# Attention scores with bias written to a buffer of their own instead of into P

### What does this kernel compute?

```python
y = _cond_layer_norm(x, cond, s1_w[i], s1_b[i], b1_w[i], b1_b[i])
y = _sparse_attention(y, src, dst, wq[i], bq[i], wk[i], bk[i], wv[i], bv[i], wo[i], bo[i])
x = x + y
y = _cond_layer_norm(x, cond, s2_w[i], s2_b[i], b2_w[i], b2_b[i])
y = jax.nn.relu(y @ m_w1[i] + m_b1[i]) @ m_w2[i] + m_b2[i]
x = x + y
...
scores = jnp.einsum('ehd,ehd->eh', q[src], k[dst])
ex = jnp.exp(scores - smax[src])
denom = jax.ops.segment_sum(ex, src, num_segments=N)
attn = ex / denom[src]
out = jax.ops.segment_sum(attn[:, :, None] * v[dst], src, num_segments=N)
```

### What was edited?

A buffer SB of 125 x 1250 fp32 is laid over lnw and the start of bvb (the value bias). `score_max` writes to SB and the exponential reads SB and writes P; that `score_max` waits for the exponential of the unit before instead of for the turns of unit U - 2. In each layer units 0, 1 and 3 of the first chunk and units 6 and 7 of the last keep to P. Since SB overwrites lnw, the weights of the second norm are loaded after the exponential of unit 5 of the last chunk, behind a new memset of lnw on POOL, and are split after that; before, they were loaded before the chunk loop. Tile lnS changes places with lnw. The semaphore `lnz` is new. The tests for units past the last chunk go: the calls that used them are never made with such a unit.

```diff
@@ -107,9 +107,12 @@
         wa_raw = place("wa_raw", [128, 3, KD, D], F32, r_kv)
         wmS = place("wmS", [128, 2, 2, KD, D], F32R, r_kv + 4 * 3 * KD * D)
         hT = place("hT", [128, 2, KD, W], F32R, r_kv + 4 * 7 * KD * D)
+        lnS = sb("lnS", [KC, 2, D], F32R)
+        r_sb = at[0]
         lnw = sb("lnw", [KC, 2, D])
-        lnS = sb("lnS", [KC, 2, D], F32R)
         bvb = sb("bvb", [T, D])
+        SB = place("SB", [T, N], F32, r_sb)
+        assert r_sb + 4 * N <= at[0]
         r_yT2 = at[0]
         bob = sb("bob", [T, D])
         b2b = sb("b2b", [T, D])
@@ -376,9 +379,6 @@
                         sp.wait_ge(s[f"bst_out{i}"], NT * 16)
                     load_o(l)
                     load_m(l)
-                sp.wait_ge(s["lnS"], 2 * l + 1)
-                settled(sp)
-                load_ln(l, s2_w, s2_b, b2_w, b2_b)
                 with sp.Fori(0, NC - 1) as g:
                     G = l * NC + g
                     sp.wait_ge(s["qg"], AHEAD + H * (G + 1))
@@ -386,6 +386,9 @@
                     for u in range(2):
                         sp.wait_ge(s["ttr"], AHEAD + (UNITS * G + UNITS - 1 + u))
                         load_bias(g + 1, u)
+                sp.wait_ge(s["lnz"], l + 1)
+                settled(sp)
+                load_ln(l, s2_w, s2_b, b2_w, b2_b)
                 sp.wait_ge(s["ttr"], AHEAD + UNITS * NC * (l + 1))
                 settled(sp)
                 load_w(m2r[:, :, :], lay(m_w2, l), "ldM2")
@@ -587,6 +590,9 @@
                         q_head(l, g_ + 1, h)
                     attn_bias(l, g_)
                 attn_bias(l, NC - 1)
+                pool.wait_ge(s["exp"], UNITS * NC * (l + 1) - 2)
+                settled(pool)
+                g.memset(lnw[:, :, :], 0.0).then_inc(s["lnz"], 1)
                 split_ln(2 * l + 1)
                 cond_chunk(2 * NC * l + NC, 0)
                 mlp_bias(l, 0)
@@ -764,11 +770,10 @@
                 act.wait_ge(s["ldM2"], 16 * (l + 1))
                 sc.activation(wmS[:, 1, 0], m2r[:, :, :], ACT.Copy).then_inc(s["wm_hi"], 1)
 
-            def exp_unit(U, u):
+            def exp_unit(U, u, own=True):
                 act.wait_ge(s["ttr"], AHEAD + U + 1)
-                if u is not None:
-                    sc.activation(P[:, u, :], P[:, u, :], ACT.Exp, bias=nmx[:, u:u + 1], scale=-1.0,
-                                  accum_out=den[:, u:u + 1]).then_inc(s["exp"], 1)
+                sc.activation(P[:, u, :], SB[:, :] if own else P[:, u, :], ACT.Exp, bias=nmx[:, u:u + 1], scale=-1.0,
+                              accum_out=den[:, u:u + 1]).then_inc(s["exp"], 1)
 
             def turn_out(U, h, u):
                 for i, (a, b) in enumerate(PIECES):
@@ -782,16 +787,16 @@
 
             def unit(G, k, last):
                 turn_out(UNITS * G + k, k // 2, k % 2)
-                if k + 2 < UNITS or not last:
-                    exp_unit(UNITS * G + k + 2, k % 2)
+                exp_unit(UNITS * G + k + 2, k % 2, not (last and k == 4))
 
             def attn_begin(U):
 
-                exp_unit(U, 0)
-                for k in range(2):
-                    turn_out(U + k, 0, k)
-                    exp_unit(U + k + 1, 1 - k)
-                exp_unit(U + 3, 1)
+                exp_unit(U, 0, False)
+                turn_out(U, 0, 0)
+                exp_unit(U + 1, 1, False)
+                turn_out(U + 1, 0, 1)
+                exp_unit(U + 2, 0)
+                exp_unit(U + 3, 1, False)
 
             def attn_first(G):
                 unit(G, 0, False)
@@ -807,13 +812,13 @@
             def attn_end(G, norm):
                 U = UNITS * G
                 for k in range(2, 5):
-                    unit(G, k, False)
+                    unit(G, k, True)
                     if k % 2:
                         attn_out(G, k // 2 - 1)
                 turn_out(U + 5, 2, 1)
                 attn_out(G, 1)
                 turn_out(U + 6, 3, 0)
-                exp_unit(U + 7, 1)
+                exp_unit(U + 7, 1, False)
                 rsqrt0(norm)
                 attn_out(G, 2)
                 turn_out(U + 7, 3, 1)
@@ -1134,13 +1139,15 @@
                 dve.wait_ge(s["v_e"], AHEAD + 2 * (l * NC + n) - 1 + u)
                 v.tensor_tensor(ztmp[:, u, :], ps_q[0:T, u, :], bvb[:, :], ALU.add).then_inc(s["vt"], 1)
 
-            def score_max(G, U, u, first):
+            def score_max(G, U, u, first=False, own=True):
                 dve.wait_ge(s["S"], U + 1)
                 dve.wait_ge(s[f"st{u}"], 32 * (G + 1))
-                if not first:
+                if own:
+                    dve.wait_ge(s["exp"], U)
+                elif not first:
                     dve.wait_ge(s["Tp"], AHEAD + (3 * (U - 1)))
                 settled(dve)
-                v.tensor_tensor_reduce(out=P[:, u, :], in0=ps_S, in1=bt[:, u, :], scale=-1.0, scalar=FLOOR,
+                v.tensor_tensor_reduce(out=SB[:, :] if own else P[:, u, :], in0=ps_S, in1=bt[:, u, :], scale=-1.0, scalar=FLOOR,
                                        op0=ALU.add, op1=ALU.min, accum_out=nmx[:, u:u + 1]).then_inc(s["ttr"], 1)
 
             def normalise(U, u):
@@ -1184,11 +1191,9 @@
 
             def unit(G, k, last):
                 n = k + 2
-                if n < UNITS or not last:
-                    score_max(G + n // UNITS, UNITS * G + n, n % 2, False)
+                score_max(G + n // UNITS, UNITS * G + n, n % 2, False, not (last and k == 4))
                 turn_low(UNITS * G + k, k // 2, k % 2)
-                if n < UNITS or not last:
-                    normalise(UNITS * G + n, n % 2)
+                normalise(UNITS * G + n, n % 2)
 
             def attn_first(l, g_):
                 for k in range(2):
@@ -1207,11 +1212,11 @@
                 G = l * NC + NC - 1
                 U = UNITS * G
                 for k in range(2, 5):
-                    unit(G, k, False)
+                    unit(G, k, True)
                     if k % 2:
                         out_low(G, k // 2 - 1)
                 turn_low(U + 5, 2, 1)
-                score_max(G, U + 7, 1, False)
+                score_max(G, U + 7, 1, False, False)
                 dve.wait_ge(s["zB"], AHEAD + 2 * NC * l + 2)
                 front_stats(f2, 0)
                 out_low(G, 1)
@@ -1272,19 +1277,19 @@
                 k_out(l, NC - 1)
                 U = UNITS * NC * l
                 v_out(l, NC - 1, 0)
-                score_max(l * NC, U, 0, True)
+                score_max(l * NC, U, 0, True, False)
                 v_out(l, NC - 1, 1)
                 if first:
                     edge_bias(NT - 2)
                 normalise(U, 0)
-                score_max(l * NC, U + 1, 1, True)
+                score_max(l * NC, U + 1, 1, True, False)
                 if first:
                     edge_bias(NT - 1)
                 turn_low(U, 0, 0)
                 normalise(U + 1, 1)
-                score_max(l * NC, U + 2, 0, False)
+                score_max(l * NC, U + 2, 0)
                 turn_low(U + 1, 0, 1)
-                score_max(l * NC, U + 3, 1, False)
+                score_max(l * NC, U + 3, 1, False, False)
                 normalise(U + 2, 0)
                 normalise(U + 3, 1)
                 with dve.Fori(0, NC - 1) as g_:
```

More of the change, by code:

```diff
@@ L242, in build @@
                      "ldA ldLN ldO ldM ldM2 woh woS oTh q_mm q_e k_mm k_e v_mm v_e "
-                     "zb zm S ttr exp dmx rden P Tp Te PV oT wo_mm zB st0 st1 qg qgh q_st q_ld khi vt vhi Thi wa_hi wa wm_hi wmS yThi hhi hraw ldG "
+                     "lnz zb zm S ttr exp dmx rden P Tp Te PV oT wo_mm zB st0 st1 qg qgh q_st q_ld khi vt vhi Thi wa_hi wa wm_hi wmS yThi hhi hraw ldG "
                      "h_mm h_e o_mm zC ldB "
```

### What does the profiler show before the change?

How to read it: one execution, slowest core, us unless ns; L and a number is a source line. 1 busy time by engine, 2 the same in 40 slices (tenths; PEclk the granted TensorE clock), 3 DMA queues, 4 the chain that set the end, 5 groups by cost and what they waited for, 6 DMA issues and landing times. The chain is left out here.

```text
span 2000.8 us, 33572 instructions
## 1 busy us (share of the span) xinstructions
PE 1916.7 (96%) x11664; PEld 1571.6 (79%) x11664; DVE 1368.3 (68%) x2830; ACT 789.4 (39%) x1527; POOL 458.3 (23%) x521
## 2 busy tenths in 40 slices
PE   6989999999999999999999999999999999899999
PEld 3446878988889888888998898889988888765543
DVE  7887668888865588878647888885488787640111
ACT  1332455555432355554224555542255554330000
POOL 1000333121332421304324112152231122500000
PEclk9999999999999999999999999999999999999999
DMA  4113462111200112011102110301121106120001
GB/s 134 43 46 73 134 191 60 36 48 37 91 32 32 51 49 58 25 48 68 43 22 80 42 36 25 115 1 42 47 61 36 35 25 167 29 51 1 0 21 31
DMA packets 50719, 108.36 MB, mean 54 GB/s; under 512 B 18143, under 2 KB 18195, under 8 KB 50608
## 3 DMA queue, kind: packets, MB, share of 16 engines
q1 hardware_dynamic: 50608, 106.87, 18.2%
HBM read 83.60 MB, written 23.25 MB: 53 GB/s over the span
## 5 line engine op out<-in xcount | busy, mean ns | idle before, releaser
L1490 PE MATMUL ps<-kT,qg 128*125 128x512 f32 (+1 forms) x1440 | 313.6, 362 | 14.2 <-DVE nmx L1143 11.5
L1490 PE MATMUL ps<-PT,V 125*128 125x250 f32 x2400 | 312.9, 284 | 1.7 <-DVE PT L1159 1.7
L1143 DVE CUSTOM_DVE_ANT_0 pbuf<-ps,bt 125x1250 f32<-125x1250 f32 x160 | 233.3, 1458 | 115.3 <-PE ps L1583 105.9
L1490 PEld LDWEIGHTS ps<-kT,qg 128*125 128x125 f32 x1440 | 246.0, 187 | 81.7 <-issue 18.9
L776 ACT ACTIVATE PT<-ps 125x500 fp32r<-125x500 f32 (+1 forms) x480 | 214.6, 520 | 237.9 <-PE ps L1583 237.9
L1490 PEld LDWEIGHTS ps<-PT,V 125*128 125x128 f32 x2400 | 289.6, 190 | 2.9 <-DVE PT L1159 2.9
L770 ACT ACTIVATE pbuf<-pbuf,nmx 125x1250 f32<-125x1250 f32 x160 | 215.0, 1344 | 165.3 <-DVE nmx L1143 165.3
L1159 DVE TENSOR_TENSOR PT<-ps,PT 125x500 fp32r<-125x500 f32 (+1 forms) x480 | 253.4, 584 | 2.5 <-ACT PT L776 2.2
L1583 PE MATMUL ps<-ident,pbuf 125*125 125x125 f32 x1600 | 205.5, 276 | 13.2 <-DVE pbuf L1152 13.2
L1583 PEld LDWEIGHTS ps<-ident,pbuf 125*125 125x125 f32 x1600 | 190.1, 191 | 16.1 <-DVE pbuf L1152 15.5
L508 POOL CAST qg<-qc 128x250 fp32r<-128x250 f32 x80 | 46.2, 578 | 475.5 <-PE ps L1490 436.8
(11 more groups left out here) (189 smaller groups left out, 2647.9 us busy)
## 6 DMA issues: line engine op xcount, KB each, us to landing
bt<-edge_bias_scratch SPq DMA_DIRECT2D x40, 546.9 KB
q_scratch<-qc SPq DMA_DIRECT2D x16, 500.0 KB, 2.6
qc<-q_scratch SPq DMA_DIRECT2D x16, 500.0 KB, 4.6
counts_scratch<-cblk SPq DMA_DIRECT2D x10, 546.9 KB
c_rows<-counts_scratch SPq DMA_DIRECT2D x10, 546.9 KB
edge_bias_scratch<-b_rows SPq DMA_DIRECT2D x10, 546.9 KB
counts<-counts_scratch SPq DMA_DIRECT2D x10, 546.9 KB
wm<-in_L_gnn_wo_dram SPq DMA_DIRECT2D x4, 1024.0 KB, 8.2
```

The lines of the kernel that those rows point to most:

```text
L1143: v.tensor_tensor_reduce(out=P[:, u, :], in0=ps_S, in1=bt[:, u, :], scale=-1.0, scalar=FLOOR, op0=ALU.add, op1=ALU.min, accum_out=nmx[:, u ...
L1490: e = mm(out_, lhs(a), rhs(b), start=start and i == 0, stop=stop and i == 2)
```

### How long did it take before?

| what | value |
|---|---|
| time, median of 3 runs | 2005.14 us (2004.68 to 2005.87) |
| the profiled execution | 2002.6 us, span 2000.8 us, clock 0.991 |
| PE busy | 1916.7 us (96%) |
| DVE busy | 1368.3 us (68%) |
| ACT busy | 789.4 us (39%) |
| L1143 `score_max`, DVE | x160, mean 1458 ns |
| L1159 `turn_low`, DVE | x480, mean 584 ns |
| L1152 `normalise`, DVE | x160, mean 945 ns |
| L776 `turn_out`, ACT | x480, mean 520 ns |
| L770 exponential, ACT | x160, mean 1344 ns |
| L470 memset of lnw, POOL | 947 ns |
| L482 and L486 `split_ln`, POOL | medians 1034 and 2376 ns |
| one issue of an lnw load, SP | about 0.3 us, twelve per norm |

### Did it help?

Faster: a run takes 1.8% less time than it did.

| | before | after |
|---|---|---|
| time, median of 4 runs each | 2005.51 us | 1970.63 us |
| ratio, 95% interval | | 0.9824 (0.9807 to 0.9841) |
| span of the profiled execution | 2000.8 us | 1966.9 us |
| mean granted clock | 0.991 | 0.993 |

What follows compares the result with a forecast made beforehand. TensorE was taken to bound the attention loop, though not at its full rate. The sum was 2005 - 27 (loop steps) - 4 (first chunk) + 5 (late weights and GpSimd) = 1979 us, range 1970 to 1993.

Steps and rivals of the forecast that it cites:

- the main cause: Attention loop: score_max no longer waits for turns of the unit two before and can start about a us earlier.
- the loss is in TensorE's steps: Attention loop: each step with only half an attend loses about 0.26 us, partly short wait, partly draining pipeline.
- The size of a step: Attention loop: 26 steps a layer, 104 in all, each losing about 0.26 us; 27 us gained.
- The first chunk: Scores behind a turn without an attend wait 1.80 us; about 1 us goes, 4 us in four layers.
- The step that failed: End of attention and GpSimd's work beside VectorE (up to 1 us a layer): 5 us in all taken off the gain.
- The late chain: End of attention: memset, issues, landing, splits, condition copy, about 12 us after unit 5's exponential; TensorE most likely doesn't wait.
- VectorE was no limit: Attention loop: VectorE needs near 4.5 + 0.2 us a unit against TensorE's 4.5, so a little gain can be lost.

### Why was the prediction right, and which of its terms were off?

The forecast was 1979 us (1970 to 1993) and the kernel took 1970.63, inside the range and close to its edge: 34.9 us faster where 26 were forecast (31.8 in a second pair of runs, 1970.94 beside 2002.76). Below, the 40 units of a layer are numbered from 0, a step is the distance on TensorE from the start of one unit's scores to that of the next, an attend is the product of a head's probabilities with V, a turn is TensorE's transposition of a unit's probabilities, and score_max is VectorE's sum of scores and bias with its row minimum.

**Right, and the main cause.** The prediction said that score_max no longer waits for the turns of an older unit, and that TensorE therefore gets the score region back in time. With that one wait put back in the changed kernel, and the buffer and the late norm weights kept, the time was 2003.3 us beside 2002.84 for the kernel before (ratio 1.000, 0.9991 to 1.001). All of the gain hangs on that wait. The new buffer matters because it makes the wait needless (with it the kernel took 1970.63 us beside 2005.51): score_max no longer overwrites probabilities that are still to be turned.

**Right: the loss is in TensorE's steps, not in the time that VectorE idles.** When score_max waited for two of the three pieces of a turn, VectorE still idled 77.8 us for turns (105.9 before the change), but it started a quarter of a microsecond earlier, the typical step fell from 4.79 to about 4.58 us, and the kernel took 1979.55 us. TensorE had half an attend to do between a turn and the next scores; the chain of turn and score_max outlasted it by a little. The Trainium skill, Perfetto Trace Analysis, section Optimization Strategy, says that the same gap repeating on the engine that should be saturated can mean that there isn't enough SBUF or PSUM for the next tile. The trace agrees for SBUF: the step fell from 4.79 to 4.57 us once one more buffer of 5,000 bytes per partition had made the wait needless.

**The size of a step: right in sum by luck.** The prediction took 0.26 us for each of 104 steps, 27 us. In the two traces steps 6 to 38 of the four layers, where they lie, gave 26.6 us (4.8 in the rest of the first chunk, 14.1 in the three middle ones, 4.4 in the two steps beside GpSimd's work, 3.3 in the rest of the last chunk and ahead of it), so the sum held, but not its pieces: a typical step in the middle of a layer gave 0.22 us, since half an attend takes 1.83 us to the next scores when nothing waits, not half of 3.56. The difference came back mainly from the two steps a layer beside GpSimd's work, which gave 0.64 and 0.46 us, and which the prediction did not set apart.

**The first chunk was undersized.** The prediction had 4 us for one wait there, that of TensorE for score_max where scores follow a turn with no attend between. The wait of 1.80 us fell to 1.10, by 0.70 where about 1 was expected, 2.9 us over the four layers. But steps 2 and 3 of the first layer gave another 1.2 us, and step 5, the one behind the wait, gave 3.0. The 1.2 us are chance: in a second execution of the changed kernel these two steps took 10.43 us, for 10.45 in the kernel before and 9.22 in the first execution, and the granted clock was 0.50 in part of them (294 to 297 us) where the first execution had 1.00. In the kernel before step 5 took 6.46 and 6.25 us in the second and third layer, for 4.84 and 4.91 in the others. The granted clock in that stretch of the second layer was 0.64 on average: it fell from 1.00 (2.4 GHz) to 0.50 (1.2 GHz) about a microsecond after TensorE had come back from the 1.80 us of idle time, and was at 1.00 again at the end. This view has the stretch up to the scores behind the wait, and the one behind it (window: us, PE, PEld, DVE, ACT and POOL busy, granted clock, DMA share, GB/s); the line of the timeline of PE below has the wait itself:

```profile
688.00:690.90 2.90, 1.14 (x11) 0.95 (x9) 2.29 (x4) 1.40 (x4) 2.72 (x4) 1.00 0.01 3
690.90:695.00 4.10, 4.05 (x17) 3.70 (x18) 2.83 (x6) 1.96 (x3) 4.10 (x4) 0.64 0.00 0
```

```profile
690.95 2.57 PE L1490 MATMUL ps<-kT,qg 128*125 128x512 f32 x9 [1.80 <-DVE nmx L1143]
```

The prediction priced the wait and not what the clock did after it. In the three kernels in which TensorE waits 1.80 us here (the kernel before, the changed kernel with the wait for the turns put back, the kernel before with the norm weights moved) the step behind it was over 6.2 us in two of four layers each time, with a stretch at 0.50 in each of these; in the five executions with waits of 1.59 or 1.10 us neither was seen in any of twenty layers.

**The step that failed: 5 us off for the late weights and for GpSimd.** The prediction took 5 us off as a cost of the late chain (memset, loads, split and condition copy at the end of a layer's attention) and of GpSimd's work beside VectorE. The late chain costs nothing that the trace shows, and the split's move away from its old place is worth something. In the last layer of the changed kernel the chain runs like this, GpSimd and then TensorE's scale and bias product:

```profile
1614.99 0.95 POOL L595 MEMSET lnw<- 96x1024 f32 x1 [29.21 <-ACT pbuf L775]
...
1621.48 1.29 POOL L485 CAST lnS<-lnw 96x1024 fp32r<-96x1024 f32 x1 [5.54 <-DMA lnw<-in_L_gnn_b_b_dram]
...
1622.96 2.38 POOL L489 TENSOR_TENSOR lnS<-lnw,lnS 17x1024 fp32r<-17x1024 f32 x1 [0.18 <-POOL lnS L485]
...
1625.60 0.39 POOL L496 CAST condc<-condS 96x250 fp32r<-96x250 f32 x1 [0.26 <-POOL lnS L489]
...
1631.02 0.94 PE L1506 MATMUL ps<-lnS,condc 96*125 96x512 f32 x3
```

It ends at 1625.99, 11.0 us after it began (12 were predicted; the weights were there 1.4 us after the last issue, not 2 to 3) and 5.0 us before TensorE comes to it. VectorE does meet it: one normalise beside the memset takes 1.35 us for 0.87, but then idles 0.73 us before the next score_max, so nothing is lost. The stretch from the last scores of a layer to the next layer takes 541.1 us for the three layers together, before and after. The split, on the other hand, used to run beside normalise in the loop. When two GpSimd operations of the same size were added back at the old place in the changed kernel, normalise took 2.99 us for 0.87, TensorE waited 0.72 us in that step, and the trace had 3.5 us more in the two steps of all four layers; the kernel took 1974.0 us beside 1970.94, with intervals that overlap, so the 3.5 us are read from the traces. The prediction thus had the right collision, VectorE with GpSimd, but at the wrong end of the layer.

The Trainium skill, SBUF — State Buffer, section Who interferes with whom, says that a VectorE operation in a two-port mode and a GpSimd operation lock each other out: the one that issues first has the shared ports for its whole instruction. The trace agrees in the main: the second of the two added operations started at 1596.44 and ended at 1598.81, normalise started at 1596.48 and was done at 1599.47, 0.66 us later, while alone it takes 0.87 in all. The other long ones ended at the same distance behind the GpSimd instruction that was running when they started: 0.67 us for the 1.62 us beside a bias addition and for the 1.76 us beside the split's subtraction in the kernel before, and for the 1.35 us beside the memset.

**The moved weights alone bring almost nothing.** In the kernel before, with the weights moved and nothing else, the time was 2001.91 us beside 2002.84 (ratio 0.9985 to 1.0003), and the trace had 1.0 us less in the two steps beside GpSimd's work. The bias additions on GpSimd still stretch one normalise to 1.62 us there. In the changed kernel the step beside the same additions takes 4.57 us for 5.21: one normalise takes 1.10 us there, since it starts later within its addition, and the score_max behind it still comes in time. Likewise, with the new buffer laid elsewhere and the split early, the kernel took 1978.3 us: 3.6 us of what it lacked lay beside the split, and 3.5 us at a wait that this placement needed in the first layer and in a stretch at a granted clock of 0.50 around it.

**VectorE was no limit.** The prediction feared that VectorE, near 4.7 us a unit (its terms add up to 4.76) against TensorE's 4.5, would eat part of the gain. It didn't: in one step of 4.56 us of the loop it was busy for 4.16, since instructions overlap at their ends, and it idles for the scores ahead of most score_max, 0.04 to 0.33 us in the short steps and over 1 us in the two long ones of a chunk.

### What carries over to other kernels?

Idle time of a side engine (105.9 us here) says only that there is a wait; what it costs is read from the saturated engine's starts, by comparing a step that waits with one that has more to do in the meantime. The cost here was a miss by a quarter of a microsecond, repeated some hundred times, and a wait shortened by that much gave most of it back. When a change moves work out of a busy loop, price the neighbours it leaves as well as those it joins: slack decides whether a collision there costs 0 or 0.9 us.

### What was not expected of the hardware?

- One GpSimd subtraction of 2.37 us stretched a VectorE instruction of 0.87 us to 2.99; a bias addition of 1.28 us stretched it to 1.62, and a memset of 0.95 us to 1.35. Each time it ended 0.66 or 0.67 us after the GpSimd instruction. The sizes were new, not the collision.
- TensorE's granted clock fell to 0.50 after an idle time of 1.80 us in two of four layers, in three kernels out of three, and in none after 1.59 or 1.10 us at the same place. In the kernel before it was 0.64 on average over the next 4.1 us, and the step took 6.46 us for about 4.85. After 2.0 us of idle time in the first layer it fell in one execution of the changed kernel and not in another. Why it fell in some layers and not in others isn't settled.
- Scores whose first weight load waited some 0.17 us cost more than that: beside the later start (1.95 us after the half attend for 1.83), it was 1.81 us from them to the turn for 1.72 without the wait.
